# Tiles written out, and four steps moved between engines, in a gated cross-attention block with a quantised feed-forward part

## The chip, the cores and the metric

The kernel runs on one core of one Trainium2 chip. The metric is device time of one execution in microseconds (us); less is better. Five engines work side by side, each through its own instructions in a fixed order: TensorE (PE in the profile; PEld is its weight load), VectorE (DVE), ScalarE (ACT), GpSimd (POOL) and SyncE (SP, which here only starts transfers). They wait for each other on semaphores.

## What is computed

```python
x = x + tanh(g_xattn) * xattn(layernorm(x), ctx, ctx, fside, gamma, beta)
x = x + tanh(g_ffn) * ffn(layernorm(x), w1, conv_w, conv_b, w2)

def xattn(q, k, v, attention_weight, gamma, beta):          # 8 heads of 32
    probs = softmax(einsum('bhqd,bhkd->bhqk', qh, kh))       # 154 keys
    top_mask = (rank of attention_weight < 32)               # 32 largest of 154
    probs = probs * top_mask
    probs = probs / (sum(probs) + 1e-5)
    out = einsum('bhqk,bhkd->bhqd', probs, vh)
    return layernorm(out) * gamma + beta

def ffn(x, w1, conv_w, conv_b, w2):                          # 256 -> 1024 -> 256
    h = bit_linear(x, w1)             # rows quantised to int8, weights to -1, 0, 1
    h = silu(depthwise_conv1d(h))     # 3 taps along the sequence
    return bit_linear(h, w2)
```

x is 2 x 1024 x 256, the context 2 x 154 x 256, the attention weights 2 x 8 x 1024 x 154, all fp32.

## The kernel before

The 2048 rows of x are cut into 16 tiles of 128 rows (`NT` = 16). The program is a software pipeline of rounds. In round i each engine runs its function `one(i, u)`, whose body calls small steps for several tiles at once: the top-32 search, scores and exponentials of tile i; mask, attention, layernorm and first product of tile t = i - 1; the convolution of tile y = i - 3; SiLU, second quantisation and second product of tile s = i - 4; and the front layernorm of tile f = i + 1. What an engine does in a round stands in the order in which `one` calls the steps, and nothing is moved later. `rounds` writes rounds 0 to 7 out, runs rounds 8 to 13 as a loop of two rounds a pass, and writes out 14 and 15 and a drain.

VectorE's search takes most of its round: `largest` finds 8 maxima of each head (`max`, 8 instructions), `knock_out` replaces them with -3.4e38 (`match_replace`, 8), four times over, and between these stand the short chains of the other tiles: `attention_out` (denominator, its inverse, the renormalising, statistics, centring and gamma), `quantise_mid` (row maximum of z), `result_stats` and `quantise_in` (normalising of x1, its row maximum, the scales). When the last `knock_out` of a tile is through, `top_done` lets the next round begin: the mask of that tile can be made, SP can load the next weights, and VectorE's own `row_max` starts.

GpSimd in a round: `keep_top` (for each half of 4 heads: mask `keep`, then `ex_rem` and `ex` times the mask), `mean_root` (mean of the front tile, from ScalarE's `front_sum`), `rescale_hid` (writes `hid`, on which the convolution works), the front `make_rstd` and `shift`, `twice_silu` (writes `z`), then rstd and residual sums of tile t.

ScalarE in a round: exponentials of the first 4 heads, output scaling, `copy_h` and `copy_scales` (out of PSUM, after the first product of the tile before), `front_sum`, two copies of the turned weights (`copy_exT`), variance, tanh + 1, the other exponentials, front normalising, `copy_qT`, attention scaling, `quantise_z`, `half_tanh` of the convolution, `copy_ziT`, `copy_y`, `quantise_x`, `copy_xiT`.

TensorE in a round: the second half of the scores, both turns of the weights, attention, the first 4 of 8 chunks of the convolution, `turn_z`, `turn_q` and the first half of the next scores, the other 4 chunks, `turn_zi`, `turn_xi`, second product, first product, and a product that spreads the row scales.

Of the kernel before, what the change touches and what calls it, by code (L numbers as in the profile page):

```python
# [16 lines left out]
ALU = mybir.AluOpType  # L17
ACT = mybir.ActivationFunctionType
AX = mybir.AxisListType.X
# [4 lines left out]
KNOCKED = -3.4028234663852886e38  # L24
LN_EPS = 1e-5
# [7 lines left out]
def gated_block(nc, x, ctx_in, fside, g_xattn, g_ffn, gamma, beta, w1, conv_w, conv_b, w2, out):  # L33
# [19 lines left out]
    with ExitStack() as stack:  # L53
# [29 lines left out]
        zsum = sb("zsum", [P, 2, H])  # L83
        keep = sb("keep", [P, H, S2], BF16)
        exT = sb("exT", [P, G, HG + 1, P])
        den = sb("den", [P, H])
# [18 lines left out]
        turn = sb("turn", [P, 1])  # L105
# [136 lines left out]
        turn_done = sem("turn_done")  # L242
# [45 lines left out]
        HEAD = LAG_OUT + 4  # L288
        CONSTS = 9 + 2 * B
# [32 lines left out]
        def _(sp):  # L322
# [23 lines left out]
            sp.wait_ge(pool_step, 1 + HG)  # L346
# [24 lines left out]
            rounds(sp, one, drain)  # L371
# [5 lines left out]
        def _(pool):  # L377
# [8 lines left out]
            for j in range(HG):  # L386
                pool.memset(vrem[SLOT * j:SLOT * j + REM, :, :, j, DH:VW], 1.0).then_inc(pool_step, 1)
                pool.wait_ge(pool_step, j + 2)
            pool.memset(cbrow[:], 0.0).then_inc(cb_zero, 1)
            pool.memset(eps_col[:], LN_EPS).then_inc(pool_const, 1)  # L390
            pool.memset(mhalf_col[:], -0.5).then_inc(pool_const, 1)
            pool.memset(root_col[:], D ** -0.5).then_inc(pool_const, 1)
# [19 lines left out]

            def mean_root(f):
# [45 lines left out]
            def add_attention(t):  # L459

                pool.wait_ge(xb_done, t + 1)
                pool.wait_ge(att3_done, t + 1)
                pool.tensor_tensor(xs[:, ds(t, 1)], xs[:, ds(t, 1)], att3[:].unsqueeze(1), ALU.add).then_inc(x1_done, 1)
# [45 lines left out]
            def one(i, u):  # L509
# [18 lines left out]
                if live(t):  # L528
                    make_rstd(t, 1)
                    add_attention(t)  # L530
# [4 lines left out]
                if live(t):  # L535
                    make_rstd(t, 2)
                    scale_diagonal(t)
                if live(i) and not (isinstance(i, int) and i == NT - 1):

                    pool.wait_ge(top_done, 2 * i + 2)  # L540
                    pool.tensor_tensor(turn[:], eps_col[:], eps_col[:], ALU.add).then_inc(turn_done, 1)
# [9 lines left out]
            rounds(pool, one, drain)  # L551
# [3 lines left out]
        def _(pe):  # L555
# [181 lines left out]
            def attention(t, v):  # L737
                exT_turn(t, v, 0)
                exT_turn(t, v, 1)
# [10 lines left out]
            def one(i, u):  # L750
                t, s, y, f, v = i - 1, i - LAG_OUT, i - LAG_OUT + 1, i + 1, 1 - u
                peeled = isinstance(i, int)
                if live(i):
                    scores(i, 1)
                if live(t):
                    attention(t, v)
# [52 lines left out]
            rounds(pe, one, drain)  # L809
# [3 lines left out]
        def _(act):  # L813
# [57 lines left out]

            def exps(t, u, g):
                act.wait_ge(max_done, 2 * t + g + 1)
                for j in range(HG):
                    h = HG * g + j
                    if j == 0 and not (isinstance(t, int) and t < 2):

                        act.wait_ge(exT_done, 2 * (t - 1))
                        act.wait_ge(o_used, t - 1)
                    act.activation(ex[:, u, h, 0:S2], sc_v[:, j // 2, j % 2], ACT.Exp, bias=negmax[:, u, h:h + 1],  # L880
                                   accum_out=zsum[:, u, h:h + 1]).then_inc(exp_done, 1)
# [79 lines left out]
            def scale_attention(t):  # L961
                act.wait_ge(att2_done, t + 1)
                act.wait_ge(rstd_done[1], t + 1)
                if not first(t):
                    act.wait_ge(x1_done, t)
                act.activation(att3[:], att2[:], ACT.Copy, scale=rstd[:, 1:2]).then_inc(att3_done, 1)
# [436 lines left out]
```

## Time and profile before

| | |
|---|---|
| median of 3 runs | 425.62 us (424.63 to 425.79) |
| span of the profiled execution | 425.3 us |
| DVE busy | 380.5 us, 89% |
| PE busy | 311.5 us, 73% |
| POOL busy | 264.5 us, 62% |
| ACT busy | 242.4 us, 57% |
| mean granted TensorE clock | 0.898 of full speed |

The busy shares are means over head, sixteen rounds and drain. Rounds are told apart in the timeline by VectorE's first reduction of a round (`negmax`, L1133); round 8 runs from 191.0 to 214.1 us, round 9 from there to 239.4 us. In the rows a start is given in us from the span's start, then the time of the group, then the engine, line and operation.

### The profile page before, as it was taken

What the parts mean: (1) busy time and instruction counts of PE and PEld (TensorE: products, weight loads), DVE (VectorE), ACT (ScalarE), POOL (GpSimd) and SP (SyncE); (2) the same over time, 40 slices, a digit from 0 to 9 for tenths busy, and PEclk for the clock granted to TensorE, in tenths of its full rate; (3) what the DMA queues carried; (4) which work ended last, traced back from release to release, by engine and by line L of the source; (5) the groups of instructions that cost most, each with busy time, mean ns of one, the idle gap of its engine ahead of it and who ended that gap; (6) DMA issues with size and microseconds to landing.
All of it is one profiled execution on the core that took longest, in us unless ns stands there. A gap on an engine that the chain in (4) does not pass through costs nothing. (4 is left out here: it accounts for less than half of the span.)

```text
span 425.3 us, 8475 instructions
## 1 busy us (share of the span) xinstructions
PE 311.5 (73%) x2228; PEld 268.7 (63%) x2228; DVE 380.5 (89%) x1884; ACT 242.4 (57%) x585; POOL 264.5 (62%) x371
## 2 busy tenths in 40 slices
PE   1457676867769786778769787867969596957895
PEld 1236464756658675767758676756858395856793
DVE  4779899999998999989998999999899989994774
ACT  3675796736464657447464657557175736544234
POOL 6239696939485676849585676859477766735100
PEclk9999995798997899798997898998889968988899
DMA  8930020202020202002020201002020200000001
GB/s 257 273 106 1 5 57 1 61 1 62 1 61 0 73 2 65 9 2 72 2 73 2 72 0 40 32 3 69 0 72 0 72 2 13 2 12 2 15 12 37
DMA packets 26672, 17.42 MB, mean 41 GB/s; under 512 B 3544, under 2 KB 26636, under 8 KB 26639
## 3 DMA queue, kind: packets, MB, share of 16 engines
q1 hardware_dynamic: 26639, 17.05, 15.1%
q8 instruction: 13, 0.21, 0.2%
q14 instruction: 20, 0.16, 0.1%
HBM read 14.95 MB, written 2.10 MB: 40 GB/s over the span
## 5 line engine op out<-in xcount | busy, mean ns | idle before, releaser
L1147 DVE MATCH_REPLACE8 wk<-top,wk 128x154 f32<-128x154 f32 x384 | 111.4, 303 | 0.0
L657 PE MATMUL ps_a<-hid,diag 128*128 128x128 f32 (+1 forms) x648 | 98.4, 306 | 0.1
L657 PEld LDWEIGHTS ps_a<-hid,diag 128*128 128x128 f32 x648 | 91.4, 213 | 3.9 <-issue 2.3
L1141 DVE MAX8 top<-wk 128x8 f32<-128x154 f32 x384 | 88.7, 302 | 0.0
L593 PE MATMUL ps_s<-kbd,qT 128*128 128x308 f32 x128 | 50.9, 529 | 19.8 <-ACT qT L923 10.0
L427 POOL TENSOR_SCALAR keep<-wk 128x616 bf16<-128x616 f32 x30 | 52.7, 1757 | 0.5 <-issue 0.5
L880 ACT ACTIVATE ex<-ps_s,negmax 128x154 f32<-128x154 f32 x128 | 47.8, 389 | 4.1 <-DVE negmax L1133 3.8
L593 PEld LDWEIGHTS ps_s<-kbd,qT 128*128 128x128 f32 x128 | 26.7, 232 | 32.9 <-issue 17.6
L887 ACT ACTIVATE exT<-ps_b 128x640 f32<-128x640 f32 x31 | 21.8, 702 | 32.9 <-PE ps_b L613 32.9
L623 PEld LDWEIGHTS ps_o<-vmain,exT 128*128 128x128 f32 x256 | 39.9, 236 | 0.0
L623 PE MATMUL ps_o<-vmain,exT 128*128 128x33 f32 (+1 forms) x256 | 39.3, 304 | 0.0
L612 PE MATMUL ps_b<-ident,ex 128*128 128x128 f32 x124 | 21.2, 298 | 24.3 <-POOL ex L433 17.8
L1147 DVE MATCH_REPLACE8 wk<-top,wt 128x154 f32<-128x154 f32 x128 | 37.1, 303 | 0.0
L612 PEld LDWEIGHTS ps_b<-ident,ex 128*128 128x128 f32 x124 | 14.9, 153 | 34.1 <-issue 32.6
L441 POOL TENSOR_TENSOR hid<-hraw,dqrow 128x1024 f32<-128x1024 f32 (+1 forms) x15 | 35.5, 2365 | 1.1 <-issue 1.1
L697 PE MATMUL ps_m<-ident_h,xi 128*128 128x128 f16 x32 | 5.4, 263 | 41.5 <-ACT xi L936 41.5
L457 POOL TENSOR_TENSOR z<-th,yrow 128x1024 f32<-128x1024 f32 x13 | 30.7, 2359 | 7.3 <-ACT th L959 7.2
L433 POOL TENSOR_TENSOR ex<-ex,keep 128x512 f32<-128x512 f32 x30 | 34.8, 1161 | 0.0
L1141 DVE MAX8 top<-wt 128x8 f32<-128x154 f32 x128 | 29.6, 304 | 5.5 <-DMA wt<-in_fside_Bx8xSxS_dram 5.5
L923 ACT ACTIVATE qT<-ps_m 128x256 f32<-128x256 f32 x16 | 6.1, 382 | 49.4 <-PE ps_m L636 49.4
L408 POOL TENSOR_TENSOR vareps<-mv,eps_col 128x1 f32<-128x1 f32 x32 | 6.2, 195 | 42.9 <-DVE mv L1157 42.7
L1133 DVE TENSOR_REDUCE negmax<-ps_s 128x4 f32<-128x616 f32 x32 | 25.3, 791 | 8.4 <-PE ps_s L593 4.9
(158 smaller groups left out, 750.2 us busy)
## 6 DMA issues: line engine op xcount, KB each, us to landing
wt<-in_fside_Bx8xSxS_dram SPq DMA_DIRECT2D x16, 616.0 KB, 4.7
out_dram<-res SPq DMA_DIRECT2D x16, 128.0 KB, 4.2
xs<-in_x_dram SPq DMA_DIRECT2D x1, 1792.0 KB, 10.6
hid<-in_L_ffn_w_dram SPq DMA_DIRECT2D x1, 1024.0 KB, 7.4
hid<-in_L_ffn_w_dram SPq DMA_DIRECT2D x2, 512.0 KB, 8.5
xs<-in_x_dram SPq DMA_DIRECT2D x1, 256.0 KB, 5.2
ctx_main<-in_ctx_dram SPq DMA_DIRECT2D x1, 256.0 KB
gam<-in_L_xattn_gamma_dram SPq DMA_DIRECT2D x1, 128.0 KB, 5.9
```

What stands on the lines that cost most here:

```text
L427: pool.tensor_scalar(keep[:, heads], wk[:, v, heads], KNOCKED, None, ALU.is_equal).then_inc(mask_done, 1)
L433: pool.tensor_tensor(ex[:, v, heads, 0:P], ex[:, v, heads, 0:P], keep[:, heads, 0:P], ALU.mult).then_inc(keep_done, 1)
L441: pool.tensor_tensor(hid[:, :, ds(col, P)], hraw[:], dqrow[:].unsqueeze(1).to_broadcast([P, HC, P]), ALU.mult).then_inc(hid_done, 1)
L457: pool.tensor_tensor(z[:], th[:], yrow[:], ALU.mult).then_inc(z_done, 1)
L593: mm = pe.matmul(ps_s[:, n, 0:2 * S2], qT[:, g], kb[:, n * 2 * S2:(n + 1) * 2 * S2], start=True, stop=True)
L612: pe.transpose(exT_ps(t, g)[:, j], ex[:, v, HG * g + j, 0:P], ident[:])
L623: mm = pe.matmul(o_ps[:, h], exT[:, g, j], vmain[:, ds(batch(t), 1), h].rearrange("p a d -> p (a d)"), start=False, stop=(j == HG - 1))
L657: mm = pe.matmul(y_ps(s)[:, c], diag[:, c, k], hid[:, c, ds(col + k, P)], start=False, stop=(k == 2))
L880: act.activation(ex[:, u, h, 0:S2], sc_v[:, j // 2, j % 2], ACT.Exp, bias=negmax[:, u, h:h + 1], accum_out=zsum[:, u, h:h + 1]).then_inc(e ...
L1133: dve.tensor_reduce(negmax[:, u, HG * g:HG * g + HG].rearrange("p (a h) -> p a h", a=2), sc_v, AX, ALU.max, negate=True).then_inc(max_done, 1)
L1141: step(dve.max(top8[:, h], src[:, u, h]))
L1147: ins = dve.match_replace(wk[:, u, h], top8[:, h], src[:, u, h], KNOCKED)
```

## The change

- `rounds` no longer loops: all tiles are written out, and the tile counts are plain numbers everywhere.
- The mask `keep` is made on ScalarE (`mask`: a Relu of the knocked-out weights with a scale and bias that give exactly 1 or 0) in place of GpSimd's comparison.
- The sum of exponentials of a head lands in a spare column of `ex_rem`, and `vrem` holds 1e-5 in the rows that meet it, so the value matmul adds the renormalising constant; VectorE's `den` instruction goes.
- ScalarE centres and scales the attention (`scale_attention` reads `att`, with the shift from GpSimd's new `make_shift`); GpSimd multiplies by gamma in `add_attention`; VectorE's centring instruction goes from the rounds.
- ScalarE normalises x1 (`normalise`); VectorE's instruction for it goes from the rounds.
- VectorE's short chains are spread between single maxima and knock-outs.
- The order changes on TensorE and ScalarE, and GpSimd's dummy instruction at the end of a round goes.

```diff
-        def rounds(eng, one, drain):
-            for i in range(-1, HEAD):
-                one(i, i % 2)
-            with eng.Fori(HEAD // 2, NT // 2 - 1) as pair:
-                one(2 * pair, 0)
-                one(2 * pair + 1, 1)
-            for i in range(NT - 2, NT):
+        def rounds(one, drain):
+            for i in range(-1, NT):
                 one(i, i % 2)
             drain()
...
+            def make_shift(t, k):
+                pool.wait_ge(rstd_done[k], t + 1)
+                pool.tensor_scalar(mshift[:, k:k + 1], mv[:, k, 0:1], rstd[:, k:k + 1], -1.0, ALU.mult,
+                                   ALU.mult).then_inc(shift_done[k], 1)
...
-                    pool.tensor_scalar(keep[:, heads], wk[:, v, heads], KNOCKED, None,
-                                       ALU.is_equal).then_inc(mask_done, 1)
+                    pool.wait_ge(exp_done, H * t + HG * (g + 1))
                     pool.wait_ge(mask_done, 2 * t + g + 1)
-                    pool.wait_ge(exp_done, H * t + HG * (g + 1))
...
+                pool.tensor_tensor(att2[:], att3[:], gam[:], ALU.mult).then_inc(gam_done, 1)
...
-            def attention(t, v):
+            def attention(t, v, i=None):
                 exT_turn(t, v, 0)
+                if i is not None and live(i):
+                    scores(i, 1)
                 exT_turn(t, v, 1)
...
+                if live(s):
+                    turn_z(s)
                 if live(y):
                     convolve(y, range(HALF))
-                if live(s):
-                    turn_z(s)
...
+            def mask(t, v, g):
+                heads = slice(HG * g, HG * g + HG)
+                act.wait_ge(top_done, 2 * t + g + 1)
...
+                act.activation(keep[:, heads], wk[:, v, heads], ACT.Relu, scale=KNOCKED_SCALE,
+                               bias=knocked_col[:]).then_inc(mask_done, 1)
...
+            def normalise(t):
+                act.wait_ge(shift_done[2], t + 1)
+                if not first(t):
+                    act.wait_ge(xi_in, t)
+                    act.wait_ge(xi_done, t)
+                act.activation(xn[:], xs[:, ds(t, 1)].rearrange("p a d -> p (a d)"), ACT.Identity, scale=rstd[:, 2:3],
+                               bias=mshift[:, 2:3]).then_inc(xn_done, 1)
...
-                if live(i):
-                    exps(i, u, 0)
-                if live(s - 1):
-                    scale_output(s - 1, v)
+                if live(t):
+                    mask(t, v, 0)
                 if live(t - 1):
                     copy_h(t - 1)
                     copy_scales(t - 1)
...
+                if live(t):
+                    mask(t, v, 1)
+                if live(i):
+                    exps(i, u, 0)
                 if live(t):
                     copy_exT(t, 0)
...
+                if live(s - 1):
+                    scale_output(s - 1, v)
...
+                if live(s):
+                    tanh_and_one(s)
                 if live(t):
                     copy_exT(t, 1)
                 if later:
+                    front_sum(f)
...
                 if live(t):
+                    normalise(t)
                     quantise_x(t)
                     copy_xiT(t)
...
+            def widest_in(t):
+                dve.wait_ge(xn_done, t + 1)
+                return step(dve.tensor_reduce(amax1[:], xn[:], AX, ALU.max, apply_absolute_value=True))
...
+                a = inverse(t)
+                largest(2, u, range(0, 2))
+                renormalise(t, a)
+                largest(2, u, range(2, 4))
+                a = attention_stats(t)
+                largest(2, u, range(4, 6))
+                spread(1, a)
+                largest(2, u, range(6, 8))
                 if live(s):
-                    quantise_mid(s, u)
...
+                    a = widest_mid(s)
+                knock_out(2, u, range(0, 1))
+                if live(s):
+                    a, _ = scales_mid(u, a)
+                knock_out(2, u, range(1, 2))
+                if live(s):
+                    inverse_mid(u, a)
+                knock_out(2, u, range(2, 8))
+                a = result_stats(t)
+                largest(3, u, range(0, 1))
+                spread(2, a)
+                largest(3, u, range(1, 8))
+                a = widest_in(t)
+                knock_out(3, u, range(0, 1))
+                a = scales_in(t, a)
+                knock_out(3, u, range(1, 2))
+                inverse_in(a)
+                knock_out(3, u, range(2, 8))
```

ScalarE from the end of one full round into the next, before (`xi` and `xiT` end the round; `ex` are the exponentials, `hraw` and `dqrow` are `copy_h` and `copy_scales`, `xrow` is `front_sum`):

```order
L936 ACTIVATE xi<-xn,qscale 128x256
L979 ACTIVATE xiT<-ps_m 128x256
L880 ACTIVATE ex,zsum<-ps_s,negmax 128x154 x4
L973 ACTIVATE res<-ps_o,dq 128x256
L986 ACTIVATE hraw<-ps_b 128x1024
L992 ACTIVATE dqrow<-ps_m 128x128
L899 ACTIVATE xrow,xsum<-xs 128x256
L887 ACTIVATE exT<-ps_b 128x640 x2
```

The same place with the change (`keep` is the mask of tile t, `th` is tanh + 1):

```order
L955 ACTIVATE xi<-xn,qscale 128x256
L1006 ACTIVATE xiT<-ps_m 128x256
L886 ACTIVATE keep<-wk,knocked_col 128x616
L1013 ACTIVATE hraw<-ps_b 128x1024
L1019 ACTIVATE dqrow<-ps_m 128x128
L886 ACTIVATE keep<-wk,knocked_col 128x616
L899 ACTIVATE ex,ex_rem<-ps_s,negmax 128x154 x4
L906 ACTIVATE exT<-ps_b 128x640
L1000 ACTIVATE res<-ps_o,dq 128x256
L978 ACTIVATE th<-th 128x1024
L906 ACTIVATE exT<-ps_b 128x640
L918 ACTIVATE xrow,xsum<-xs 128x256
```

The second mask stands behind `hraw` and `dqrow`, and `xrow` has gone from ahead of both `exT` copies to behind them and behind `th`.

ScalarE at the end of a full round, before (`th` is the tanh of the convolution's output, `ziT` and `yrow` are copies out of PSUM):

```order
L944 ACTIVATE th<-ps_a 128x1024
L929 ACTIVATE ziT<-ps_m 128x1024
L955 ACTIVATE yrow<-ps_a 128x1024
L936 ACTIVATE xi<-xn,qscale 128x256
L979 ACTIVATE xiT<-ps_m 128x256
```

and with the change:

```order
L963 ACTIVATE th<-ps_a 128x1024
L948 ACTIVATE ziT<-ps_m 128x1024
L974 ACTIVATE yrow<-ps_a 128x1024
L992 ACTIVATE xn<-xs,mshift,rstd 128x256
L955 ACTIVATE xi<-xn,qscale 128x256
```

`xn`, which VectorE made for itself before, now comes from ScalarE, behind the three passes over the convolution's output.

TensorE in the middle of a full round, before: the last of four chunks of the first half of the convolution, and what follows (`z` is turned at L726, `qn` at L636, L593 are scores):

```order
L655 MATMUL ps_a<-ones_row,cbias 128x128
L657 MATMUL ps_a<-hid,diag 128x128 x3
L726 MATMUL ps_b<-ident,z 128x128 x8
L636 MATMUL ps_m<-ident,qn 128x128 x2
L593 MATMUL ps_s<-kbd,qT 128x308 x2
```

With the change, from the second turn of the weights to the first chunk of the convolution:

```order
L617 MATMUL ps_b<-ident,ex 128x128 x4
L618 MATMUL ps_b<-ident,ex_rem 128x128
L624 MATMUL ps_o<-vrem,exT 128x132
L628 MATMUL ps_o<-vmain,exT 128x33 x4
L731 MATMUL ps_b<-ident,z 128x128 x8
L660 MATMUL ps_a<-ones_row,cbias 128x128
L662 MATMUL ps_a<-hid,diag 128x128 x3
```

The turn of `z` has moved from behind the first half of the convolution to ahead of it.

## Rows read from the trace of the kernel before

**Rows 1.** The page, part 1: busy us, share of the span, instructions.

```profile
PE 311.5 (73%) x2228; PEld 268.7 (63%) x2228; DVE 380.5 (89%) x1884; ACT 242.4 (57%) x585; POOL 264.5 (62%) x371
```

**Rows 2.** Busy time by stretch, rounds 4 to 14: length, engines, clock, DMA.

```profile
sum 262.60, PE 203.32 PEld 180.44 DVE 249.21 ACT 150.60 POOL 181.82; mean PE 18.48 PEld 16.40 DVE 22.66 ACT 13.69 POOL 16.53
```

**Rows 3.** VectorE's waits: us in total, times, longest us.

```profile
DVE amax L1227 <- PE ps_b L726: 6.8, 5, 1.5
```

**Rows 4.** Timeline of VectorE, round 8: start us, us, engine, line, operation.

```profile
204.62 0.15 DVE L1179 SCALAR_TENSOR_TENSOR den<-zsum,ps_o 128x8 f32<-128x8 f32 x1
...
206.62 1.21 DVE L1227 TENSOR_REDUCE amax<-ps_b 128x1 f32<-128x1024 f32 x1
...
211.56 0.41 DVE L1214 TENSOR_SCALAR xn<-xs,mv,rstd 128x256 f32 x1
212.00 0.42 DVE L1216 TENSOR_REDUCE amax<-xn 128x1 f32<-128x256 f32 x1
...
212.65 0.16 DVE L1223 RECIPROCAL qscale<-ramax 128x1 f32<-128x1 f32 x1
...
214.14 0.80 DVE L1133 TENSOR_REDUCE negmax<-ps_s 128x4 f32<-128x616 f32 x1 [0.20 <-DVE wk L1147]
```

**Rows 5.** Timeline of ScalarE, rounds 8 and 9.

```profile
210.64 1.02 ACT L944 ACTIVATE th<-ps_a 128x1024 f32<-128x1024 f32 x1 [1.28 <-PE ps_a L657]
...
213.37 0.52 ACT L936 ACTIVATE xi<-xn,qscale 128x256 f16<-128x256 f32 x1
...
214.97 0.39 ACT L880 ACTIVATE ex<-ps_s,negmax 128x154 f32<-128x154 f32 x1 [0.33 <-DVE negmax L1133]
...
216.80 1.04 ACT L986 ACTIVATE hraw<-ps_b 128x1024 f32<-128x1024 f32 x1
...
217.86 0.45 ACT L899 ACTIVATE xrow<-xs 128x256 f32 x1
...
218.76 0.70 ACT L887 ACTIVATE exT<-ps_b 128x640 f32<-128x640 f32 x1 [0.36 <-PE ps_b L613]
...
222.97 1.05 ACT L959 ACTIVATE th<-th 128x1024 f32<-128x1024 f32 x1
...
225.37 0.61 ACT L911 ACTIVATE qn<-xrow,nshift,rstd 128x256 f32<-128x256 f32 x1
```

**Rows 6.** Timeline of GpSimd, round 9.

```profile
214.18 1.76 POOL L427 TENSOR_SCALAR keep<-wk 128x616 bf16<-128x616 f32 x1
...
220.97 0.19 POOL L415 TENSOR_TENSOR nmean<-xsum,mean_col 128x1 f32<-128x1 f32 x1
...
221.61 2.37 POOL L441 TENSOR_TENSOR hid<-hraw,dqrow 128x1024 f32 x1 [0.18 <-issue]
...
224.99 2.36 POOL L457 TENSOR_TENSOR z<-th,yrow 128x1024 f32<-128x1024 f32 x1
```

**Rows 7.** Timeline of TensorE, round 8 and the start of round 9.

```profile
201.05 0.22 PE L655 MATMUL ps_a<-ones_row,cbias 97*128 97x128 bf16 x1
...
204.25 1.09 PE L726 MATMUL ps_b<-ident,z 128*128 128x128 f32 x8
...
206.21 1.27 PE L593 MATMUL ps_s<-kbd,qT 128*128 128x308 f32 x4 [0.65 <-ACT qT L923]
207.32 0.22 PE L655 MATMUL ps_a<-ones_row,cbias 97*128 97x128 bf16 x1
...
214.94 1.06 PE L714 MATMUL ps_b<-xiT,w1T 128*128 128x128 bf16 x16
```

**Rows 8.** Busy time by stretch, two stretches at the lower clock (PEclk 0.50).

```profile
191.71:195.13 3.42, 3.42 (x25) 2.92 (x26) 3.42 (x21) 2.34 (x10) 3.24 (x4) 0.50 0.86 223
...
222.43:229.26 6.83, 6.83 (x35) 6.71 (x35) 6.69 (x38) 3.56 (x13) 4.76 (x5) 0.50 0.01 2
```

**Rows 9.** Timeline of TensorE, first such stretch.

```profile
191.71 0.40 PE L697 MATMUL ps_m<-ident_h,xi 128*128 128x128 f16 x2 [2.89 <-ACT xi L936]
...
193.61 1.79 PE L714 MATMUL ps_b<-xiT,w1T 128*128 128x128 bf16 x16
```

More of the change, by code:

```diff
@@ L104, in gated_block @@
         vareps = sb("vareps", [P, 3])
-        turn = sb("turn", [P, 1])
+        mshift = sb("mshift", [P, 3])
+        knocked_col = sb("knocked_col", [P, 1])
         rstd = sb("rstd", [P, 3])
@@ L241, in gated_block @@
         rstd_done = [sem(f"rstd_done{k}") for k in range(3)]
-        turn_done = sem("turn_done")
+        shift_done = [sem(f"shift_done{k}") for k in range(3)]
+        gam_done = sem("gam_done")
+        xn_done = sem("xn_done")
         xb_done = sem("xb_done")
@@ L369, in drain @@
                     one(i, i % 2)
-            rounds(sp, one, drain)
+            rounds(one, drain)
             for u in range(2):
@@ L536, in one @@
                     make_rstd(t, 2)
+                    make_shift(t, 2)
                     scale_diagonal(t)
-                if live(i) and not (isinstance(i, int) and i == NT - 1):
-                    pool.wait_ge(top_done, 2 * i + 2)
-                    pool.tensor_tensor(turn[:], eps_col[:], eps_col[:], ALU.add).then_inc(turn_done, 1)
             def drain():
@@ L549, in drain @@
                 scale_diagonal(NT - 1)
-            rounds(pool, one, drain)
+            rounds(one, drain)
         @block.tensor
@@ L807, in drain @@
                     second_product(s, NT)
-            rounds(pe, one, drain)
+            rounds(one, drain)
         @block.scalar
@@ L1011, in one @@
                     front_norm(1)
-                later = live(f) and not (peeled and i < 1)
+                later = live(f) and i > 0
                 if later:
                     front_waits(f)
-                if live(i):
-                    exps(i, u, 0)
-                if live(s - 1):
-                    scale_output(s - 1, v)
+                if live(t):
+                    mask(t, v, 0)
                 if live(t - 1):
@@ L1038, in one @@
                 if later:
+                    front_sum(f)
+                if i == 2:
+                    weights_ratio(1)
+                    weights_round(1)
+                if i == 0:
+                    copy_qT(1)
+                if i == 1:
+                    weights_ratio(0)
+                if later:
                     front_variance(f)
-                if live(s):
-                    tanh_and_one(s)
                 if live(i):
                     exps(i, u, 1)
-                if peeled and i == 0:
+                if i == 0:
                     weights_abs(0)
@@ L1049, in one @@
                     front_norm(f)
-                if peeled and i == 1:
+                if i == 1:
                     weights_round(0)
-                if peeled and i == 2:
+                if i == 2:
                     weights_sign(1)
-                if live(f) and not (peeled and i == 0):
+                if live(f) and i != 0:
                     copy_qT(f)
@@ L1098, in drain @@
                 copy_ziT(NT - 1)
-            rounds(act, one, drain)
+            rounds(one, drain)
         @block.vector
@@ L1213, in quantise_in, with scales_in @@
                 row = xs[:, ds(t, 1)].rearrange("p a d -> p (a d)")
[L1214 to L1216 removed]
+                dve.tensor_scalar(xn[:], row, mv[:, 2, 0:1], rstd[:, 2:3], ALU.subtract, ALU.mult).then_inc(xn_done, 1)
+            def widest_in(t):
+                dve.wait_ge(xn_done, t + 1)
+                return step(dve.tensor_reduce(amax1[:], xn[:], AX, ALU.max, apply_absolute_value=True))
+            def scales_in(t, a):
                 dve.wait_ge(dve_step, a)
@@ new lines, in one @@
+                if i == 0:
+                    largest(2, u, range(H))
+                    knock_out(2, u, range(H))
+                    row_max(i, u, 0)
+                    largest(3, u, range(H))
+                    knock_out(3, u, range(HG))
+                    row_max(i, u, 1)
+                    knock_out(3, u, range(HG, H))
+                    return
+                a = inverse(t)
+                largest(2, u, range(0, 2))
+                renormalise(t, a)
+                largest(2, u, range(2, 4))
@@ L1377, in drain @@
                 output(NT - 1, 1, dq_last)
-            rounds(dve, one, drain)
+            rounds(one, drain)
 _INS = ['x', 'ctx_1024', 'fside_Bx8xSxS2_0', 'g_xattn', 'g_ffn', 'L0_xattn_gamma', 'L0_xattn_beta', 'L0_ffn_w1',
```

204 lines of the change are left out of this document (93 added, 111 removed).

## The prediction

> **What bounds the kernel now.** I read the page first. VectorE is busy 89% of the span, the others 57 to 73% [rows 1]. The busy time by stretch then shows rounds 4 to 14: 262.6 us for 11 rounds, 23.87 us each, of which VectorE works 22.66 [rows 2]. Its idle time there is small: 6.8 us in five waits on the turned z (L1227), and about 0.2 us at the end of a round [rows 3, 4]. So today a steady round is VectorE's own instruction time, and its waits are the exception.
>
> That is only half the reading, because the change adds a wait. VectorE can keep its pace today since it asks the other engines for little, and early. It needs the attention's output, z turned, and two tiny values from GpSimd. It makes `xn` itself (L1214) and takes its row maximum at once (L1216). ScalarE, meanwhile, ends `yrow` about 0.8 us before the round is over (213.37, where `xi` starts, against 214.14) [rows 4, 5], and TensorE's convolution feeds that. TensorE, ScalarE and GpSimd therefore have a chain about as long as VectorE's round. Nobody notices, because no instruction of VectorE hangs on its end.
>
> **What the change takes from VectorE.** From `den` to the next independent instruction goes 204.62 to 206.62, 2.0 us, a chain in which each instruction waits for the one before [rows 4]. `den` and the centring leave it, and maxima fill the gaps of the four that stay: I count 1.0 us saved (an estimate, half). `xn` and its wait go, 211.56 to 212.00, 0.44 us, and some gaps behind it: 0.5. The end of the round and its register work: 0.3. Together 1.8 us a round, so VectorE's own work and gaps would come to 23.1 - 1.8 = 21.3 us. The bounds are 1.3 (the instructions alone) and 2.2.
>
> **What it takes from GpSimd.** Two masks of 1.76 us [rows 6] go, and the dummy instruction. A product with gamma and two small shifts come. GpSimd ends up lighter by more than 2 us, but what matters is the order. `mean_root`, `hid`, the front rstd and `z` follow each other in it, and `mean_root` waits for ScalarE's `xrow`.
>
> **The wait it adds.** VectorE's `amax<-xn` now waits for ScalarE's `xn`. Behind that waiting instruction stand all eight knock-outs of the last search step, so the end of the tile's search, `top_done`, and with it the next round. On ScalarE `xn` stands behind `th`, `ziT` and `yrow`, so behind the whole convolution of the round. On TensorE the first half of the convolution now stands behind the turn of z, and z is written by GpSimd in the same round, behind `ex` of the tile whose search has just ended. That closes a ring from one round's quantisation scale to the next one's. Its length, piece by piece, at the full TensorE clock:
>
> 1. VectorE's reciprocal 0.16, then from the start of `xi` (213.37) to the end of the first product (214.94 + 1.06 = 216.00), 2.63 [rows 4, 5, 7]: 2.8 us.
> 2. ScalarE, which must take these products out ahead of the second mask: `hraw` and the scales 1.06 (216.80 to 217.86); the mask 0.7; four exponentials and `res` 1.83 (214.97 to 216.80); two `exT` at 0.70 less 0.1 of overlap, 1.2; tanh + 1, 0.95; `xrow` 0.5 [rows 5]: 6.25 us. The mask is not in the trace. It has 616 columns; 256 with a pointer for scale and bias took 0.61 (`qn`), 1024 took 1.05 [rows 5]. Between them lies 0.82, less the overlap 0.7; the ends are 0.5 and 1.0.
> 3. GpSimd from `nmean` to the end of `z`, 220.97 to 224.99 + 2.36: 6.4 us [rows 6].
> 4. TensorE: turn of z, turn of qn and the copy up to the scores 1.96 (204.25 to 206.21); first half of the convolution 3.20 (201.05 to 204.25); scores 1.11; second half up to `th` 3.32 (207.32 to 210.64): 9.6 us [rows 5, 7].
> 5. ScalarE from `th` to where `xi` stood, 2.73 (210.64 to 213.37), then `xn` at 0.61, as `qn`: 3.35 us [rows 5].
> 6. VectorE from `amax` to the reciprocal 0.65 (212.00 to 212.65) and the two knock-outs that now lie between, 0.3 each (four fill most of 212.65 to 213.94) [rows 4]: 1.25 us.
>
> Hand-overs between engines add about 0.4. The ring is **30.0 us**, against 21.3 for VectorE's work. So the ring sets the round. Before, the turn of z and the convolution's halves stood the other way round (the first half began at 201.05, 3.2 us ahead of z turned), and nothing led from `yrow` back to VectorE.
>
> What of the moved work is free: VectorE's shorter chains, GpSimd's lighter load, the gamma product, the added shifts and the memsets at the head all lie beside the ring. If the ring were not there, they would count. The next weights are asked for at `top_done` and needed a whole round later; they stay hidden.
>
> **The clock.** In two stretches of two rounds the granted clock is 0.50, the 1.2 GHz level, for 3.42 and 6.83 us [rows 8]; the first begins where TensorE had stood 2.89 us for `xi` [rows 9]. In the ring TensorE stands twice: some 5.5 us between the last `exT` copy's products and z (pieces 2 and 3), and some 4.7 between the end of the convolution and `xi` (pieces 5, 6 and the start of 1). At the lower clock piece 1 grows by 1.6: from 191.71 to 193.61 + 1.79 it took 3.7 [rows 9], and from the end of `xi` at 213.89 to 216.00 at full clock 2.1 [rows 5, 7]. Piece 4 loses half of such a stretch, 1.7 to 3.4. I take 1.6 + 2.4 = 4.0, so a round of 34.1 us; the ends are 30.0 and 37.
>
> The Trainium skill bears on this in "TensorE: Matmul & The Clock Gate", Part 1: the half rate is the default, and activity releases it. By that rule both bursts start low in every round, for the ring 30.0 + 1.6 + 3.4 = 35.0 and for the total 557 us; the rows show a stand that was followed by the lower clock, and no row here has stands this long in a steady round.
>
> **The mask's place.** A pass over 128x616 cost VectorE 0.80 us (the reduction at 214.14) [rows 4], and the mask on ScalarE is put at 0.7. On VectorE two would cost 1.6 us of a round that the ring leaves idle anyway. The Trainium skill, "ScalarE: Activation LUTs", Rules for kernel authors, wants relu on VectorE rather than ScalarE. By it piece 2 loses 0.7 and the total comes 8 us lower; no run here shows that.
>
> **The sum.** The profiled execution took 425.3 us, the median run 425.62; I add 0.3 for that. Rounds 4 to 14 go from 23.87 to 34.1: 11 x 10.23 = 112.5. Rounds 0 to 3 and 15 have only parts of the ring (no z before round 4, no front tile in 15); I put 9 us on all of them together, between 0 and 20. The drain has no such round; I leave it. 425.6 + 112.5 + 9 = **547 us**.
>
> **Rivals.**
> - The clock stays up: rounds of 30.0, 11 x 6.1 = 67, total about 502 us. For it speaks that the convolution gives TensorE some ten dense microseconds a round; against it the two stands, both longer than the 2.89 us that was followed by the lower clock [rows 9].
> - The clock stays low throughout: piece 4 loses another 4 us or more, a ring over 38, total over 590.
> - A shorter ring: ScalarE's `hraw` and `xrow` come early enough that the second mask and the mean don't wait for them, as when GpSimd goes from `ex` straight to `hid`. Then piece 2 shrinks by some 5 us and the round is near 25: 441 us. Against it stands ScalarE's order, mask behind `hraw`, `xrow` behind both `exT`.
> - The other side, faster: VectorE's work sets the end. It holds from the point where `xn` is ready 18 us into the round, about 3 us ahead of its end, so that the convolution ends by 15 us. Then 15 rounds save 1.8 us, 27, and the five waits on z go, 6.8 [rows 3]: 392 us. For it: that VectorE is the busiest engine and has 1.8 us less to do. Against it: before, the convolution ended 3.5 us ahead of the round's end (210.64 against 214.14) [rows 4, 5], and now it starts later.
>
> **How the numbers follow.** Forecast (rounds of 31 to 37) 0.66; clock up 0.14; clock low throughout 0.07; shorter ring 0.06; VectorE sets the end 0.06; no change 0.01. The range takes in the forecast's bounds and nearly all of the clock's upper case, 485 to 592, and leaves out 0.19. A measurement of this kernel tells 0.3% from no change. Faster by more than that 0.06, within it 0.01, slower 0.93.
>
> **What would show it.** Right: VectorE has a long wait in each full round at the reduction of `xn`, ended by ScalarE's `xn`, and one at the reduction of z, ended by TensorE; its busy time per round is near 21 us while rounds last over 30; TensorE's longest waits are for GpSimd's `z` and ScalarE's `xi`; the mean granted clock falls from 0.898. GpSimd's `nmean` waits for `xrow`. Wrong: `xn` ready before VectorE asks for it, rounds of 21 to 22 us, and no long wait of TensorE for z. A mask far from 0.7 us, or a clock that does not fall, would move the size and not the sign.

## The result and the profile after

The changed kernel took 556.17 us (median of 4 runs, 554.80 to 557.23) against 425.71 for the kernel before beside it (4 runs, 424.63 to 429.54): the ratio is 1.305, with a 95% interval of 1.299 to 1.310. The forecast was 547 us, in a range of 485 to 592. The span of the profiled execution grew from 425.3 to 553.9 us.

The page of the changed kernel, part 1, answers to [rows 1]:

```profile
PE 356.3 (64%) x2228; PEld 306.4 (55%) x2228; DVE 360.1 (65%) x1838; ACT 272.8 (49%) x630; POOL 226.8 (41%) x376
```

VectorE does 20.4 us less work in all and its share falls from 89% to 65%. No engine is busy two thirds of the time, so the kernel now waits. TensorE's busy time rises by 45 us with the same 2228 instructions: they ran slower. Rounds 4 to 14 as one stretch, to set against [rows 2] (length, busy time of PE, PEld, DVE, ACT, POOL, granted clock, DMA share, GB/s):

```profile
109.33:486.39 377.06, 248.56 (x1533) 218.47 (x1532) 234.91 (x1234) 173.96 (x417) 153.46 (x242) 0.73 0.09 23
```

That is 34.28 us a round, of which VectorE works 21.36; before it was 23.87 and 22.66. The granted clock is 0.73 there; over the whole span it fell from 0.898 to 0.760. The waits, with columns as in [rows 3], first VectorE's:

```profile
DVE stats L1188 <- POOL xs L470: 48.3, 14, 4.3
DVE amax L1263 <- ACT xn L992: 45.7, 15, 3.6
DVE amax L1285 <- PE ps_b L731: 39.5, 11, 4.5
DVE negmax L1164 <- PE ps_s L598: 22.6, 18, 3.3
DVE rden L1215 <- PE ps_o L628: 17.7, 12, 3.9
```

and TensorE's:

```profile
PE ps_m L702 <- ACT xi L955: 69.5, 16, 4.8
PE ps_b L731 <- POOL z L460: 47.6, 11, 5.2
```

VectorE stands at five places in a round and none of them alone explains ten microseconds. Such a list doesn't say which wait to remove: in a ring every member waits for the one ahead of it. What says it is one lap, followed from hand to hand. Here is the timeline of the changed kernel from one quantisation scale of x1 (L1275) to the next, columns as in [rows 4]:

```profile
278.90 0.15 DVE L1275 RECIPROCAL qscale<-ramax 128x1 f32<-128x1 f32 x1
279.09 0.51 ACT L955 ACTIVATE xi<-xn,qscale 128x256 f16<-128x256 f32 x1 [1.32 <-DVE qscale L1275]
279.66 0.40 PE L702 MATMUL ps_m<-ident_h,xi 128*128 128x128 f16 x2 [4.81 <-ACT xi L955]
...
281.55 1.91 PE L719 MATMUL ps_b<-xiT,w1T 128*128 128x128 bf16 x16
...
283.50 1.02 ACT L1013 ACTIVATE hraw<-ps_b 128x1024 f32<-128x1024 f32 x1 [2.33 <-PE ps_b L719]
284.58 0.81 ACT L886 ACTIVATE keep<-wk,knocked_col 128x616 bf16<-128x616 f32 x1
...
286.93 1.66 PE L598 MATMUL ps_s<-kbd,qT 128*128 128x308 f32 x4 [1.52 <-ACT ex L899]
...
288.38 1.06 PE L617 MATMUL ps_b<-ident,ex 128*128 128x128 f32 x4
...
289.23 0.42 PE L618 MATMUL ps_b<-ident,ex_rem 128*128 128x128 f32 x1
...
289.69 0.70 ACT L906 ACTIVATE exT<-ps_b 128x640 f32<-128x640 f32 x1 [0.92 <-PE ps_b L618]
290.29 0.41 ACT L918 ACTIVATE xrow<-xs 128x256 f32<-128x256 f32 x1
290.60 0.19 ACT L918 ACTIVATION_READ_ACCUMULATOR xrow<-xs 128x1 f32 x1
290.87 0.19 POOL L420 TENSOR_TENSOR nmean<-xsum,mean_col 128x1 f32<-128x1 f32 x1 [3.83 <-ACT xrow L918]
...
294.62 2.34 POOL L460 TENSOR_TENSOR z<-th,yrow 128x1024 f32<-128x1024 f32 x1
297.02 1.97 PE L731 MATMUL ps_b<-ident,z 128*128 128x128 f32 x8 [4.43 <-POOL z L460]
298.89 1.59 PE L662 MATMUL ps_a<-hid,diag 128*128 128x128 f32 x6
...
308.54 1.02 ACT L963 ACTIVATE th<-ps_a 128x1024 f32<-128x1024 f32 x1 [3.09 <-PE ps_a L662]
...
311.26 0.61 ACT L992 ACTIVATE xn<-xs,mshift,rstd 128x256 f32<-128x256 f32 x1
311.90 0.42 DVE L1263 TENSOR_REDUCE amax<-xn 128x1 f32<-128x256 f32 x1 [3.57 <-ACT xn L992]
...
313.00 0.15 DVE L1275 RECIPROCAL qscale<-ramax 128x1 f32<-128x1 f32 x1
```

The lap takes 34.10 us, as the round does, and wherever it passes from one engine to the next the second begins at most 0.1 us after the first is done. That is how a ring is known. Two bursts of TensorE in it, the products at 281.55 and the turn of z at 297.02, come after its two long stands, that is idle waits (4.81 and 4.43 us), and both run at the lower clock. The scores and the turn of the weights from 286.93 on, behind a third stand of 1.52 us, run partly at it; what follows 301.60, the second half of the convolution with it, runs at full clock. Busy time by stretch over these four places:

```profile
279.60:283.90 4.30, 4.24 (x28) 3.56 (x28) 4.21 (x22) 1.48 (x4) 1.50 (x2) 0.50 0.43 90
284.70:292.50 7.80, 6.28 (x34) 5.47 (x34) 5.90 (x32) 6.32 (x20) 3.06 (x5) 0.78 0.04 12
297.00:301.30 4.30, 4.28 (x20) 4.16 (x21) 2.27 (x11) 0.00 (x0) 0.93 (x3) 0.50 0.01 4
301.60:308.90 7.30, 6.74 (x58) 5.97 (x55) 3.45 (x19) 2.24 (x4) 3.77 (x7) 1.00 0.00 0
```

### The profile page after: what moved, and what is told of

Its sections match the earlier page's. It is cut to its first block and busy times, and to the rows that moved or that the text cites. A ratio compares the mean times of both kernels' runs of the same rounds, so it can differ in the third digit from the quotient of the medians.

```text
span 553.9 us, 8077 instructions
## 1 busy us (share of the span) xinstructions
PE 356.3 (64%) x2228; PEld 306.4 (55%) x2228; DVE 360.1 (65%) x1838; ACT 272.8 (49%) x630; POOL 226.8 (41%) x376
## 5 line engine op out<-in xcount | busy, mean ns | idle before, releaser
L662 PE MATMUL ps_a<-hid,diag 128*128 128x128 f32 x648 | 102.3, 314 | 0.0
L731 PE MATMUL ps_b<-ident,z 128*128 128x128 f32 x96 | 22.7, 415 | 47.6 <-POOL z L460 47.6
L731 PEld LDWEIGHTS ps_b<-ident,z 128*128 128x128 f32 x96 | 18.2, 217 | 48.9 <-POOL z L460 48.9
L467 POOL TENSOR_TENSOR att<-att,gam 128x256 f32<-128x256 f32 x15 | 10.9, 726 | 77.2 <-ACT att L984 77.2
L1285 DVE TENSOR_REDUCE amax<-ps_b 128x1 f32<-128x1024 f32 x13 | 15.9, 1223 | 39.9 <-PE ps_b L731 39.5
L628 PE MATMUL ps_o<-vmain,exT 128*128 128x33 f32 x256 | 41.3, 315 | 0.0
L1164 DVE TENSOR_REDUCE negmax<-ps_s 128x4 f32<-128x616 f32 x32 | 25.6, 799 | 23.9 <-PE ps_s L598 22.6
L1188 DVE BATCH_NORM_STATS2 stats<-xs 128x6 f32<-128x256 f32 x16 | 6.8, 427 | 48.3 <-POOL xs L470 48.3
L434 POOL TENSOR_TENSOR ex_rem<-ex,keep 128x104 f32<-128x104 f32 x30 | 11.6, 386 | 64.9 <-ACT keep L886 64.9
L1180 DVE MATCH_REPLACE8 wk<-top,wt 128x154 f32<-128x154 f32 x128 | 37.1, 302 | 0.0
L1263 DVE TENSOR_REDUCE amax<-xn 128x1 f32<-128x256 f32 x16 | 6.7, 419 | 45.7 <-ACT xn L992 45.7
L617 PE MATMUL ps_b<-ident,ex 128*128 128x128 f32 x124 | 27.8, 367 | 12.7 <-ACT hraw L1013 8.7
```

Source lines behind the costliest of these rows:

```text
L434: pool.tensor_tensor(ex_rem[:, v, heads, 0:REM], ex[:, v, heads, P:S2], keep[:, heads, P:S2], ALU.mult).then_inc(rem_done, 1)
L467: pool.tensor_tensor(att2[:], att3[:], gam[:], ALU.mult).then_inc(gam_done, 1)
L617: pe.transpose(exT_ps(t, g)[:, j], ex[:, v, HG * g + j, 0:P], ident[:])
L628: mm = pe.matmul(o_ps[:, h], exT[:, g, j], vmain[:, ds(batch(t), 1), h].rearrange("p a d -> p (a d)"), start=False, stop=(j == HG - 1))
L662: mm = pe.matmul(y_ps(s)[:, c], diag[:, c, k], hid[:, c, ds(col + k, P)], start=False, stop=(k == 2))
L731: tr = pe.transpose(zT_ps(y)[:, c * P:c * P + P], z[:, c], ident[:])
```

## The experiments

The theory: the ring sets the round, closed by three orders (`xn` on ScalarE behind the convolution, the turn of z ahead of the convolution, `xrow` behind the copies of the weights), and stretched by the clock that falls in its two stands. The rivals: that the masks on ScalarE or the written-out tiles cost the time, that the clock alone does, or that the ring has another member. All lengths of rounds below are VectorE's, from first maximum to first maximum, as a mean of rounds 4 to 14. e1 to e5, e7 and e9 were run once each, and where e1 to e4 ran, the kernel before took 429.78 us in its one run; differences of a few us between these runs mean little.

### One order undone at a time

`e1_xn_vector` takes ScalarE's `normalise` and its shift out, and VectorE makes `xn` again:

```diff
                 largest(3, u, range(1, 8))
+                normalise(t)
                 a = widest_in(t)
```

> The change with one part undone: VectorE normalises x1 for itself again, right ahead of its row maximum; all else as changed. Ring theory: nothing of VectorE hangs on the end of the convolution any more, but a second, shorter ring is left (turn of qn, its copy, attention scaling, x1, VectorE's statistics), some 3 to 5 us shorter than 34.1: rounds of 29 to 31, total 500 to 525 us; the wait for xn (45.7 us) is gone and that for x1 (48.3 us) stays. Rival, load on ScalarE: only the 0.6 us pass a round comes back, total about 546.

Measured: 533.83 us, rounds of 32.35. It saved 22 us, less than I expected. The wait for `xn` is gone, but these two are as they were, and the one for the second half of the scores grew from 22.6 to 37.1 us:

```profile
DVE stats L1186 <- POOL xs L470: 52.8, 14, 6.2
DVE amax L1283 <- PE ps_b L730: 39.0, 11, 4.5
```

So VectorE was a member of the ring that it can do without. The lap also closes on ScalarE alone: `th`, `ziT` and `yrow` of one round stand ahead of `xi`, and with it of the first product, `hraw` and `xrow`. Without `xn` and VectorE's part that lap is pieces 2, 3 and 4 (6.25, 6.4, 9.6), ScalarE's 2.73 from `th` to `xi`, 2.63 from `xi` to the first product and 0.4 of hand-overs: 28.0 at full clock, 32.0 with the 4.0 for the clock, against 32.35 measured. I worked this out after the run, and that the clock costs the same 4.0 there is assumed. The trace of e1 has the lap: from `xi` at 267.27 to `xi` at 300.26 it takes 32.99 us, as the round does (32.98), and at each of its hand-overs the second engine begins within 0.1 us.

`e2_z_late` puts TensorE's turn of z back behind the first half of the convolution:

```diff
-                if live(s):
-                    turn_z(s)
                 if live(y):
                     convolve(y, range(HALF))
+                if live(s):
+                    turn_z(s)
```

> The change with one part undone: the turn of z stands behind the first half of the convolution again. Ring theory: 3.2 us of convolution leave the ring and TensorE stands less ahead of z, so the clock falls less: rounds of 28 to 31, total 485 to 525 us, TensorE's wait for z (47.6 us) under 10. Rival, the turn of z early is what feeds VectorE: VectorE's wait for z (39.5 us) grows and the total does not fall.

Measured: 516.34 us, rounds of 30.27, the most of the three. The convolution then waits for `hid` (19.3 us in all), which GpSimd makes ahead of z, and TensorE no longer waits for z. VectorE's wait for z turned did grow, as the rival has it, from 39.5 to 49.9 us, but the total fell by 40.

`e3_sum_early` puts `front_sum(f)`, which makes `xrow`, ahead of both copies of the turned weights:

```diff
+                if later:
+                    front_sum(f)
                 if live(t):
                     copy_exT(t, 0)
...
                 if live(t):
                     copy_exT(t, 1)
-                if later:
-                    front_sum(f)
```

> The change with ScalarE's row sum of the front tile ahead of both exT copies again; all else as changed. Ring theory: exT, res, tanh + 1 and exT leave the ring, 2.5 us: rounds of 31 to 32, total 520 to 532 us, GpSimd's wait for the sum (61.2 us) down to 25 or less. Rival, no ring through GpSimd's mean: under 3 us.

Measured: 525.76 us, rounds of 31.87, in the middle of what I expected. GpSimd makes z earlier: TensorE's wait for it falls from 47.6 to 22.0 us.

`e4_mask_first` puts the second mask ahead of `copy_h`:

```diff
                 if live(t):
                     mask(t, v, 0)
+                    mask(t, v, 1)
                 if live(t - 1):
                     copy_h(t - 1)
                     copy_scales(t - 1)
-                if live(t):
-                    mask(t, v, 1)
```

> The change with the second mask ahead of ScalarE's copy of the first product. GpSimd's longest single wait by sum is for masks (64.9 us in 29). Ring theory: the ring runs over the copy and the exponentials in any case and only the mask's own 0.7 us leaves it: 6 to 12 us less, 544 to 550. Rival, the mask on ScalarE is the cause as the wait's sum says: GpSimd starts 2 us a round earlier, and 25 us or more go.

Measured: 554.05 us, rounds of 34.01: 2 us, less than I expected and about what executions of one kernel differ by, and the rival is out. In the changed kernel GpSimd's two largest waits in front of z were these:

```profile
POOL ex_rem L434 <- ACT keep L886: 64.9, 29, 3.3
POOL nmean L420 <- ACT xrow L918: 61.2, 15, 4.9
```

and with the mask earlier:

```profile
POOL nmean L420 <- ACT xrow L918: 85.1, 15, 6.1
...
POOL ex_rem L434 <- ACT keep L886: 31.1, 15, 3.3
```

One wait lost 34 us and the other, next in GpSimd's order, gained 24. GpSimd was early for `xrow` either way. The larger of the two waits was not the one to remove.

### The tiles written out

`e8_unroll` is the kernel before with all rounds written out in place of its loop, and nothing else.

> The kernel before with its tiles written out and nothing else. The loop's own cost is VectorE's idle time at the ends of rounds 7, 9 and 11 (0.4 to 0.8 us) and some register work: 2 to 3 us less, about 423. Rival, more instructions to fetch: no gain or slower.

Measured: 427.18 us over 10 runs, ratio 0.999 (0.996 to 1.002). The writing out is neither part of the loss nor the saving that I expected.

### The clock

`e7_warm` is the changed kernel with idle matmuls in TensorE's two stands, 32 ahead of the turn of z and 28 ahead of `turn_xi`. Their results are never read.

```diff
+                    pe.wait_ge(yrow_done, y)
+                    for _ in range(32):
+                        pe.matmul(ps_a[:, 0, 0:P], ones[:], ident[:], start=True, stop=True)
                     turn_z(s)
...
                     turn_zi(s)
+                    for _ in range(28):
+                        pe.matmul(ps_b[:, 0, 0:P], ones[:], ident[:], start=True, stop=True)
```

> The change with idle work added to TensorE: 32 matmuls of constants ahead of the turn of z and 28 ahead of the turn of xi in each full round, into banks that are overwritten next. They leave the ring as it is and fill both stands. If the lower clock costs 4 us of the ring's 34.1: clock near 1.0 in the full rounds, rounds of 30 to 31, total 508 to 525 us. If the clock has no part in it: no gain, or slower by the added work, 556 us or more.

Measured: 563.27 us, slower than the changed kernel, though its rounds of 34.13 are about the changed kernel's 34.28; rounds 1 to 3 and 15 grew by 9 us. My sizing was wrong, as TensorE's timeline shows:

```profile
292.98 7.39 PE L767 MATMUL ps_a<-ident,ones 128*128 128x128 f32 x64
300.21 1.04 PE L731 MATMUL ps_b<-ident,z 128*128 128x128 f32 x8
```

32 matmuls left 64 records and lasted 7.39 us, 0.23 each, more than the stand that they were to fill. The turn of z follows at full clock (1.04 against 1.97 us), but late. So `e9_warm_fit` has 18 and 16 of them.

> As the run with idle work on TensorE, with the work cut to the stands: each idle matmul took 0.23 us, twice what was planned, so that the 32 ended 3 us after z was ready; now 18 and 16. If the lower clock costs 4 us of the ring's 34.1: rounds of 30 to 31.5 at a clock above 0.9, total 508 to 525 us. If the clock has no part in it: rounds stay at 34, total 553 or more.

Measured: 526.23 us. Rounds 4 to 14 have a mean of 30.84 and most lie between 29.4 and 31.0. One of them, by stretch:

```profile
236.00:267.00 31.00, 25.80 (x209) 23.41 (x208) 21.42 (x113) 15.90 (x40) 14.09 (x22) 0.94 0.11 30
```

The clock is 0.94 there against 0.73, VectorE's work is unchanged, and the ring is still closed: VectorE waits 47.4 us for `xn` in all. The order of the program is the changed kernel's, so filling these two stands is worth 34.28 - 30.84 = 3.4 us of a round. The 30.84 that remain are not yet the ring at full clock: the third stand, ahead of the scores, was not filled, and the scores behind it take longer than in the changed kernel (1.66 us in the lap above; 1.27 at full clock, at 304.10 there):

```profile
299.59 2.42 PE L598 MATMUL ps_s<-kbd,qT 128*128 128x308 f32 x4 [1.52 <-ACT ex L904]
```

The total misses my upper bound by 1 us, because rounds 1 to 3 and round 15 grew by 3.0 and 4.9 us over the changed kernel's. Round 3, at 29.5, has no idle matmuls: the first half of its convolution took 5.95 us, at the lower clock, where the changed kernel, with the same program up to there, took 3.14.

### All orders undone, and what then holds the round

`e5_orders` joins the edits of e2, e3 and e4; `e6_orders_xn` adds that of e1.

> The change with three orders undone together (turn of z behind the first half of the convolution, the row sum early, the second mask ahead of the copy); xn stays on ScalarE behind the convolution. Ring theory: the ring is still closed but some 10 us shorter, about 24 at a clock near 0.95: total 435 to 455 us. Rival, the moves of work between engines cost by themselves: over 470.

> The same three orders, and xn on VectorE again. Ring theory: nothing is left but VectorE's own work, 21.3 + 0.4 for xn, rounds of 21.7 to 22.5: total 395 us (388 to 410), below the kernel before. Rival, masks, centring and gamma on ScalarE and GpSimd cost by themselves: 425 us or more.

Measured: e5 453.14 us, rounds of 25.6, with 33.9 us of VectorE's time still lost to `xn`; e6 434.24 us, rounds of 23.72. One of e6's four runs took 423.68, the others 434.07 to 435.94; the trace is of one at 434.41, and the odd one was not followed up. So the three orders alone take back 103 of the 130 us (e5), and with `xn` on VectorE again 122 (e6, by its median). The masks, the attention's scaling and the constant stay where the change put them. One by one, e2, e3 and e4 took 6.7 us off the round; together 8.7. In e6 VectorE no longer waits for `xn`, nor TensorE for GpSimd's z. But it does not take 388 to 410: VectorE's work of 21.5 us does not set the round, and three waits are left.

Three kernels go after these. `e10_yrow_last` is e6 with ScalarE's `copy_y` behind `xi` and `xiT`:

```diff
-                if live(y):
-                    copy_y(y)
...
                 if live(t):
                     quantise_x(t)
                     copy_xiT(t)
+                if live(y):
+                    copy_y(y)
```

> The three orders undone and xn on VectorE, as in the run that came to 434 (rounds of 23.7), and one order more: ScalarE copies y (yrow) behind xi and its turned copy instead of ahead of them. Theory: what holds that run is a second ring without VectorE, from the convolution over th, ziT, yrow, xi, first product, its copy, exponentials, row sum, GpSimd's hid and z and back to the convolution, 22 us at full clock and more as the clock falls; yrow is 0.9 us of it: rounds of 22 to 23, total 412 to 425 us. Rival, VectorE's own chains hold it: no change, 430 or more.

Measured: 431.92 us, ratio 1.011 (1.007 to 1.014), rounds of 23.79: not the 412 to 425 us that I expected. `e11_tuned` adds `front_sum(f + 1)` directly behind `front_norm(f)`, so that the mean never waits.

> The same, and ScalarE's row sum of the tile after next's front moved ahead of the copy of qT, where ScalarE waits in any case, so that GpSimd's mean never waits for it. Theory: the second ring is then near 18 us and VectorE's work, 21.3 + 0.4, sets the round: 21.7 to 22.5, total 400 to 412 us, faster than the kernel before. Rival: another ring of the same length is left, 420 or more.

Measured: 431.72 us, ratio 1.009 (1.006 to 1.013), rounds of 23.78: no gain over e10. VectorE's waits are now:

```profile
DVE amax L1285 <- PE ps_b L730: 16.0, 12, 1.3
DVE negmax L1164 <- PE ps_s L597: 11.8, 13, 3.3
DVE stats L1188 <- POOL xs L470: 9.0, 3, 5.3
DVE rden L1215 <- PE ps_o L627: 8.8, 14, 3.9
```

`e12_exps_ahead` changes two orders in e11, ScalarE's first exponentials ahead of `hraw`, and the turn of z behind the third chunk of the convolution:

```diff
+                if live(i):
+                    exps(i, u, 0)
                 if live(t - 1):
                     copy_h(t - 1)
                     copy_scales(t - 1)
-                if live(i):
-                    exps(i, u, 0)
...
-                    convolve(y, range(HALF))
+                    convolve(y, range(HALF - 1))
                 if live(s):
                     turn_z(s)
+                if live(y):
+                    convolve(y, range(HALF - 1, HALF))
```

> The kernel e11 with two orders changed: ScalarE runs the first four exponentials of a tile ahead of the copies hraw and dqrow, and TensorE turns z behind the third chunk of the convolution in place of the fourth. In e11's steady round (220.46 to 243.91) VectorE still waits three times: 0.73 for the second half of the scores, which stood 0.82 for the exponentials; 0.49 for the attention's output; 1.34 for z turned, z itself being ready at 232.55 and its turn started at 233.50, behind the fourth chunk. Theory: these waits come from the orders alone. The scores then start about 1.0 us earlier, the second copy exT and all behind it with them, and z's turn 0.8 earlier: rounds of 22.0 to 22.8 and 408 to 420 us. Rival: hraw, 1.6 us later, holds hid and with it the convolution, so the same waits come back: rounds near 23.8 and 427 to 434 us.

Measured: 431.32 us, ratio 1.012 (1.009 to 1.015), rounds of 23.95. The gain that I expected failed to come, as with e10 and e11; the size is the rival's, the path another. (The traces of e10 and e12 are of the slowest of their executions, 435.66 us each.) Its timeline from one round's first reduction to the second:

```profile
223.97 0.80 DVE L1166 TENSOR_REDUCE negmax<-ps_s 128x4 f32<-128x616 f32 x1
...
224.50 1.50 ACT L887 ACTIVATE keep<-wk,knocked_col 128x616 bf16<-128x616 f32 x2
...
225.90 0.39 ACT L900 ACTIVATE ex<-ps_s,negmax 128x154 f32<-128x154 f32 x1
...
227.35 1.05 ACT L1014 ACTIVATE hraw<-ps_b 128x1024 f32<-128x1024 f32 x1
...
228.54 0.71 PE L616 MATMUL ps_b<-ident,ex 128*128 128x128 f32 x4 [3.22 <-POOL ex L436]
...
229.26 2.26 PE L597 MATMUL ps_s<-kbd,qT 128*128 128x308 f32 x4
...
231.56 0.80 DVE L1166 TENSOR_REDUCE negmax<-ps_s 128x4 f32<-128x616 f32 x1 [0.96 <-PE ps_s L597]
```

The turn of the weights at 228.54 is put down to GpSimd's `ex`, but that was written by 226.96 (1.16 from 225.80). What ended at 228.40 is `hraw`: it reads the first product out of `ps_b`, into which the weights are turned. And the scores stand behind that turn on TensorE. So masks, exponentials and `hraw` form one queue on ScalarE in front of the second half of the scores, and changing places within it didn't help. The two masks are 1.5 us of that queue; in the kernel before they were GpSimd's. That a round without them there, or with the scores ahead of the turn, would be shorter is read from these rows and was not tried. A rival was not tried either: behind the stand of 3.22 us the scores ran at a granted clock of 0.50 and took 2.26 us, against 1.27 at full clock, so filling that stand might serve as well.

The steady rounds of e11 (23.78) are as long as those before (23.87), and against that trace what e11 still loses lies at the start: rounds 1 to 3 take 73.6 us against 67.1, 6.5 us more, while VectorE waits 9.0 there for x1 (`stats<-xs`, above) and waited 0.4 before. Against the trace of e8, the same kernel written out with the same span of 425.3, it is half and half: rounds 1 to 3 take 70.0 there and the steady ones 23.44, so e11 loses 3.6 at the start and 3.8 in rounds 4 to 14. At the start ScalarE and GpSimd also prepare the weights, and the chain to x1 has two more instructions on GpSimd, the shift and gamma. I did not take that part apart. No kernel of this study is shown to beat the one before: e10 to e12 are about 1% slower, and e6's one run of 423.68 lies among those of the kernel before beside it (423.44 to 429.44).

## Why the prediction was right

**The reading of the profile** held. VectorE's work set the round before, and the change hung an instruction of VectorE on the end of the convolution. The new waits named ahead are all there: `xn` 3.57 us and z 3.75 in the lap shown, TensorE's for `xi` 4.81 (4.7 forecast) and for z 4.43 (5.5), GpSimd's `nmean` for `xrow` 3.83. One was not named: VectorE's wait for x1 (`stats<-xs`), 48.3 us in all. It lies within the time that the ring leaves idle, and had no price in the sum.

**VectorE's saving**: its work fell from 22.66 to 21.36 us a round, by 1.30, the forecast's lower bound ("the instructions alone"). The 21.3 of the forecast counted the gaps in, and how many of those went can't be read in a kernel that waits. The saving bought nothing, as forecast: it lies beside the ring.

**The ring's pieces**, from the lap above:

| piece | forecast, full clock | measured |
|---|---|---|
| 1 scale to first product | 2.8 | 4.56 at the lower clock (forecast 4.4 there) |
| 2 ScalarE `hraw` to `xrow` | 6.25 | 7.37 |
| 3 GpSimd `nmean` to z | 6.4 | 6.09 |
| 4 TensorE turn of z to `th` | 9.6 | 11.52 (forecast 12.0 with the clock) |
| 5 ScalarE `th` to `xn` | 3.35 | 3.33 |
| 6 VectorE `amax` to the scale | 1.25 | 1.10 |
| hand-overs | 0.4 | 0.13 |

Piece 2 was mis-sized, by 1.1 us: I counted ScalarE's own work, but the second `exT` stands 0.92 for TensorE's turn of the weights, which now lies behind the scores. And that stand is the clock's: scores and turn took 2.72 us from 286.93 to 289.65, at a granted clock of 0.65, where the same two took 1.11 and 0.74 at full clock (304.10 to 305.21, 284.67 to 285.41), 0.87 less. The mask itself was right: 0.70 us from its start to the next instruction's. Piece 4, the hand-overs and piece 3 made up for the 1.1; that is luck. The Trainium skill, "ScalarE: Activation LUTs", Rules for kernel authors, would have the mask on VectorE; no run here tried that. e4 shows that with the mask's place alone at most 2 us change.

**The clock** at 4.0 us a round: e9 gives 3.4 as the difference of the means, and the lap about 1.8 in piece 1 (3.86 us from the end of `xi` to the first product's, against 2.1 at full clock) and 2.1 in piece 4 (turn of z and the first two chunks, 4.57 us from 297.02 to 301.59, against 2.49 in e9). The third stretch, which the prediction didn't have ("TensorE stands twice"), cost 0.87 in the lap; in e9 it was 0.6 longer still (3.31 us from 299.59 to 302.90), which would explain why e9 gives less than 1.8 + 2.1. In the lap the clock's share is then 4.8 us and the ring without it 29.3, against 4.0 and 30.0 forecast: the two errors all but cancel. The Trainium skill, "TensorE: Matmul & The Clock Gate", Part 1, has the half rate as the default state, which activity releases; the trace agrees: both bursts behind the long stands show 0.50. The 35.0 that the prediction drew from it was 0.7 too much for the round, the 34.1 from the rows 0.2 too little.

**The sum**: rounds 4 to 14 gave 377.06 - 262.60 = 114.5 us, 112.5 forecast. The other rounds gave 14.1 in place of 9: 13.3 in rounds 1 to 3, 1.1 in round 15 with the drain, and 0.3 less at the head. This is the term that missed most. Rounds 1 to 3 have no z, but `xn` and x1 already wait there for ScalarE (`stats<-xs` 2.7 to 4.3 us in each). The last 2 us are my 0.3 for what lies around the span: the kernel before takes 2.0 to 2.6 us beyond its span in later runs, so the profiled execution was one some 1.7 us longer than the median. 2.0 + 5.1 + 2.0 is the 9.1 us between 547.1 and 556.2.

**The rivals**: the clock staying up would have given 502; e9, in which matmuls kept it up in two of the three places, took 526: of the 24 us between, 9 lie in rounds of 30.84 in place of 30.0, 13 in rounds 1 to 3 and 15, which grew by 22 against the 9 of the sum, and 2 around the span. The shorter ring at 441 needed the order that e5 has (453). VectorE setting the end, 392, occurred in none: e6 and e10 to e12 took these waits away and stopped at 431 to 434 (one run of e6 apart).

## What to carry to other kernels

Moving a step off the busiest engine saves its time only if that engine does not then have to wait for it. Look at what the receiving engine has queued ahead, follow that queue's suppliers back, and see whether they lead to the step's own consumer one round earlier: if they do, and the lap is longer than any engine's work, its length is the new round. To find which order to mend, follow one lap hand to hand; the largest wait in the list can be one whose removal only lengthens the next (e4), and many waits of like size can be one ring and not many causes, as here.

When that ring is gone, another limit can stand close behind. Here, as the rows of e12 have it, it is a queue through a shared place: a PSUM bank that is read late holds up whatever is to be written there, and the profile can name another releaser.

## What the hardware showed

A fp32 matmul of 128x128 took 0.23 us and left two records (e7, 64 for 32), while the 8 turns of z, fp32 too, left one each at 0.13 us, all at full clock. Whoever fills a stand with matmuls should size them by a row.

Filling stands with idle work paid: TensorE was 44 us busier than in the changed kernel and the kernel 30 us faster (e9, 526.23 against 556.17), since each stand of 4.4 to 4.8 us was followed by 0.50 of the clock in the work that the ring waited for.
